# Gates and 1/Z at the branch outputs, one PSUM accumulation per half image, and seam work placed in the next image's tiles

**Trace summary.** The page is one execution under the profiler, slowest core; times in us unless marked ns, Lnnn a source line. Parts: engine busy times, 40 slices in busy tenths (PEclk is TensorE's granted clock), DMA queues, the critical chain, the costliest instruction groups (busy, mean ns, idle before and its releaser), DMA issues.

```text
span 791.0 us, 16898 instructions
## 1 busy us (share of the span) xinstructions
PE 657.4 (83%) x5198; PEld 497.5 (63%) x5198; DVE 518.3 (66%) x1757; ACT 427.1 (54%) x1259; POOL 236.0 (30%) x341
## 2 busy tenths in 40 slices
PE   2998999995999997889998687776879868979972
PEld 1684686663577655548664455543778757979971
DVE  4208678858977966887895678779766323554433
ACT  1228725555843563773355375335757545968851
POOL 3100142002024542004353200515243544533540
PEclk9999999997999999799999877857999979999995
DMA  8200000001000010000003700021014222253214
GB/s 304 105 0 28 2 6 1 2 1 54 0 3 5 25 32 27 1 0 5 2 28 94 202 1 1 8 49 52 21 32 132 59 65 72 72 185 89 66 44 163
DMA packets 36331, 40.27 MB, mean 51 GB/s; under 512 B 12164, under 2 KB 27796, under 8 KB 35956
## 3 DMA queue, kind: packets, MB, share of 16 engines
q1 hardware_dynamic: 30388, 27.70, 12.0%
q0 software_dynamic: 4704, 9.40, 3.6%
q10 hardware_dynamic: 1152, 2.10, 0.7%
HBM read 25.87 MB, written 15.17 MB: 52 GB/s over the span
## 4 chain that ended last, share of the span: by engine, by line
DVE 38%; PE 37%; issue 7%; another core or an unknown queue 5%; POOL 3%; DVEq 3%; ACT 3%; DMA 3%; SPq 1%; POOLq 0%; ACTq 0%
DVE nmx L1195 6%; PE ps L1731 6%; PE ps L1671 5%; PE ps L1676 4%; DVE r_P L1205 4%; DVE t_tok L1320 3%; DVE x_tok L1180 3%; PE ps L2091 3%; PE ps L2109 3%; PE ps L1815 3%; DVEq L1573 2%; PE ps L1746 2%; DVE xwin L1579 2%; PE ps L1788 2%
## 5 line engine op out<-in xcount | busy, mean ns | idle before, releaser
L906 ACT ACTIVATE r_P<-ps,nmx 128x225 f32<-128x225 f32 (+1 forms) x192 | 86.1, 470 | 67.3 <-DVE nmx L1195 65.6
L1574 DVE TENSOR_TENSOR hv<-ps,x_sb 128x128 f32<-128x128 f32 x78 | 22.7, 291 | 96.1 <-remote 50.1
L758 POOL DMA_INDIRECT xs_d<-pay,pos x64 | 66.7, 1042 | 61.4 <-DVE r_P L1205 38.6
L1195 DVE TENSOR_REDUCE nmx<-ps 128x4 f32<-128x900 f32 (+1 forms) x64 | 73.3, 1154 | 4.1 <-PE ps L1788 3.4
L780 POOL DMA_INDIRECT z_d<-xhatT,xrow_room x54 | 51.8, 959 | 78.5 <-DVE xhatT L1586 60.9
L1671 PE MATMUL ps<-ident,r_P 128*128 128x128 f32 (+1 forms) x384 | 59.0, 300 | 16.5 <-DVE R L1220 11.9
L1671 PEld LDWEIGHTS ps<-ident,r_P 128*128 128x128 f32 (+1 forms) x384 | 49.3, 162 | 36.0 <-DVE r_P L1205 22.8
L2091 PE MATMUL ps<-xwin,wx_room 128*128 128x128 f32 x416 | 61.2, 291 | 4.8 <-issue 4.2
L682 POOL TENSOR_TENSOR rstd<-vpe,minus_half 128x8 f32<-128x8 f32 x8 | 13.3, 1666 | 167.8 <-DVE vpe L1139 167.8
L2091 PEld LDWEIGHTS ps<-xwin,wx_room 128*128 128x128 f32 x416 | 55.2, 205 | 7.3 <-issue 6.0
L732 POOL TENSOR_TENSOR r_gh<-r_gh,nmw 113x392 f32<-113x392 f32 (+1 forms) x20 | 15.5, 774 | 148.3 <-DVE nmw L1234 148.0
(11 more groups left out here) (233 smaller groups left out, 1488.4 us busy)
## 6 DMA issues: line engine op xcount, KB each, us to landing
xrow_room<-xs_d SPq DMA_DIRECT2D x54, 65.0 KB
x_sb<-x SPq DMA_DIRECT2D x4, 512.0 KB, 3.6
w_sb<-w1k SPq DMA_DIRECT2D x1, 2048.0 KB, 8.6
w_sb<-w1v SPq DMA_DIRECT2D x1, 2048.0 KB, 13.0
w_sb<-fw SPq DMA_DIRECT2D x1, 2048.0 KB, 9.3
w_sb<-fw SPq DMA_DIRECT2D x4, 512.0 KB, 9.7
r_vw<-z_d SPq DMA_DIRECT2D x8, 256.0 KB
kbdw<-z_d SPq DMA_DIRECT2D x8, 256.0 KB, 5.1
```

Of the source, the lines that this page charges most:

```text
L758: gp.indirect_dma_start(xs_d, bass.IndirectOffsetOnAxis(pos[:, NT * k + t:NT * k + t + 1], 0), pay[:, k, t, :], None).then_inc(scattered, 16)
L906: last = sc.activation(Pb[t % NRING][:, h, 0:m], bank(name)[:, (h % 2) * m:(h % 2) * m + m], ACT.Exp, bias=nmx[:, t % NRING, h:h + 1], acc ...
L1195: ve.tensor_reduce(nmx[:, t % NRING, :].rearrange("p (a h) -> p a h", a=2), v.rearrange("p a (h m) -> p a h m", h=2), AX.X, ALU.max, negat ...
```

**Old kernel.**

| | before |
|---|---|
| time, median of 3 runs | 764.18 us (763.24 to 765.53) |
| span of the profiled execution | 791.0 us |
| TensorE matmul busy | 657.4 us (83%) |
| VectorE busy | 518.3 us (66%) |
| ScalarE busy | 427.1 us (54%) |
| GpSimd busy | 236.0 us (30%) |
| chain that ended last | VectorE 38%, TensorE 37%, issue 7% |

**Computes.**

```python
# cmp: attention of every token to 225 compressed blocks; slc: to 256 tokens of 16 chosen blocks; win: in 7x7 windows
out_cmp = (softmax(q_c @ kch.T * SCALE) @ vch) @ proj_cmp_w + proj_cmp_b        # 4 heads of 32
out_slc = (softmax(q_s @ ksh.T * SCALE) @ vsh) @ proj_slc_w + proj_slc_b
out_win = window_attn(x) @ win_proj_w + win_proj_b
g = sigmoid(gelu(xs @ gate_w1 + gate_b1) @ gate_w2 + gate_b2)                   # 3 gates per token
x = x + g[..., 0:1] * out_cmp + g[..., 1:2] * out_slc + g[..., 2:3] * out_win
...
t = t + sum over the top 2 of 8 experts of weight * FFN_e(layernorm(t))
```

**Modification.** The sums Z of the selected branch are kept per tile, and its probabilities stay undivided; VectorE multiplies 1/Z by the gate into a tensor by tokens, TensorE transposes it, ScalarE copies it out, and the copy of the branch output out of PSUM becomes a multiplication by it. The compressed and the window outputs are multiplied by their gates, likewise transposed to channels, where they leave PSUM. The three projections and the three biases (a product with the transposed gates) of a half image are accumulated in one PSUM bank, and one addition to the image replaces the combination. The first half is done in the last selected tile. Window keys, compressed values and gates, selected queries, the row variances, normalisation and payload move from the seam into the next image's compressed tiles, and the work that stood there moves to later tiles. The diff, cut to its core:

```diff
@@ -246,14 +251,17 @@
 def compressed_extras(b, t):
 
     h, prev = b + 1, b - 1
-    following = {0: ("xt0", "xt1"), 5: ("xh0", "xh1"), 6: ("kc0", "kc1"), 7: ("vc0", "vc1")}
-    before_it = {1: ("tt0", "tt1"), 3: ("rt",), 8: ("rk",)}
-    own = {2: ("qw0", "vw0"), 3: ("vw1",), 4: ("qw1",), 8: ("qw2",), 9: ("vw2",), 10: ("vw3",)}
+    following = {3: ("xt0", "xt1"), 6: ("xh0", "xh1"), 8: ("kc0", "kc1"), 9: ("vc0", "vc1")}
+    before_it = {2: ("tt0", "tt1"), 3: ("rt",), 9: ("rk",)}
+    late_head = {0: ("gv", "kw0"), 1: ("kw1",), 4: ("kw2",)}
+    own = {1: ("vw0",), 4: ("gc0", "gc1"), 5: ("qs0", "qs1", "qw0"), 6: ("qw1",), 7: ("vw1", "qw2"),
+           8: ("gb",), 10: ("vw2", "vw3", "gw0", "gw1")}
     names = [f"Oc0@{b}"] if t == O_LAG + 1 else []
     if h < B:
         names += [f"{n}@{h}" for n in following.get(t, ())]
     if prev >= 0:
         names += [f"{n}@{prev}" for n in before_it.get(t, ())]
+        names += [f"{n}@{b}" for n in late_head.get(t, ())]
     return names + [f"{n}@{b}" for n in own.get(t, ())]
...
@@ -903,8 +923,9 @@
                 act.wait_ge(max_ready, b * 2 * NT + (NT if s == "s" else 0) + t + 1)
                 for h in range(HEADS):
                     name = f"S{s}{t}{'ab'[h // 2]}@{b}"
+                    total = Z[:, t % NRING, h:h + 1] if s == "c" else Zs[:, t, h:h + 1]
                     last = sc.activation(Pb[t % NRING][:, h, 0:m], bank(name)[:, (h % 2) * m:(h % 2) * m + m], ACT.Exp,
-                                         bias=nmx[:, t % NRING, h:h + 1], accum_out=Z[:, t % NRING, h:h + 1])
+                                         bias=nmx[:, t % NRING, h:h + 1], accum_out=total)
                     if h % 2:
                         last.then_inc(read_sem(name), 1)
 
...
@@ -1172,20 +1211,27 @@
 
                 dve.wait_ge(gate_exp_ready, h + 1)
                 link(ve.tensor_scalar(ge[:, :, :], ge[:, :, :], 1.0, None, ALU.add))
-                link(ve.reciprocal(gtok[:, :, :], ge[:, :, :]))
-
-            def gated_bias(b, i):
-
-                for t in range(NT):
-                    last = ve.scalar_tensor_tensor(
-                        out=x_tok[b % 2][:, t, :], in0=rows[:, ROW_PROJ + C * i:ROW_PROJ + C * i + C],
-                        scalar=gtok[:, t, i:i + 1], in1=x_tok[b % 2][:, t, :], op0=ALU.mult, op1=ALU.add)
-                link(last)
-
-            def branch_output(b, s, i, dst):
-                name = f"O{s}{i}@{b}"
+                ve.reciprocal(gtok[:, :, :], ge[:, :, :]).then_inc(gates_ready, 1)
+                dve.wait_ge(gates_ready, h + 1)
+
+            def selected_scales(b, i):
+
+                q = slice(HT * i, HT * i + HT)
+                dve.wait_ge(*copied(f"Ss{HT * i + HT - 1}b@{b}"))
+                link(ve.reciprocal(rZs[:, q, :], Zs[:, q, :]))
+                ve.tensor_tensor(z_by_token(i).rearrange("p (t h d) -> p t h d", t=HT, h=HEADS),
+                                 rZs[:, q, :].unsqueeze(3).to_broadcast([128, HT, HEADS, HD]),
+                                 gtok[:, q, 1:2].unsqueeze(3).to_broadcast([128, HT, HEADS, HD]), ALU.mult)\
+                  .then_inc(rzs_ready, 1)
+
+            def branch_output(b, s, i):
+
+                name, scale = f"O{s}{i}@{b}", f"{'gc' if s == 'c' else 'zs'}{i}@{b}"
+                dst, by = (ocT, g_cmp) if s == "c" else (osT, z_slc)
+                dve.wait_ge(*copied(scale))
                 dve.wait_ge(*filled(name))
-                ve.tensor_copy(dst[:, 512 * i:512 * i + 512], bank(name)).then_inc(read_sem(name), 1)
+                ve.tensor_tensor(dst[:, 512 * i:512 * i + 512], bank(name), by[:, 512 * i:512 * i + 512], ALU.mult)\
+                  .then_inc(read_sem(name), 1)
 
             def maxima(b, s, t, m):
 
@@ -1196,12 +1242,12 @@
                                  v.rearrange("p a (h m) -> p a h m", h=2), AX.X, ALU.max, negate=True)\
                   .then_inc(max_ready, 1)
 
-            def divide(b, s, t, m):
-
-                dve.wait_ge(*copied(f"S{s}{t}b@{b}"))
+            def divide(b, t):
+
+                dve.wait_ge(*copied(f"Sc{t}b@{b}"))
                 link(ve.reciprocal(rZ[:, t % NRING, :], Z[:, t % NRING, :]))
                 for h in range(HEADS):
-                    v = Pb[t % NRING][:, h, 0:m]
+                    v = Pb[t % NRING][:, h, 0:NB]
                     last = ve.tensor_scalar(v, v, rZ[:, t % NRING, h:h + 1],
                                             None, ALU.mult)
                 last.then_inc(prob_ready, 1)
...
@@ -1249,10 +1295,12 @@
                 dve.wait_ge(*filled(name))
                 for w in range(4 * q, min(4 * q + 4, NWIN)):
                     r0, nr, c0, ncol = window(w)
-                    last = ve.tensor_scalar(
-                        owT[:, :].rearrange("p (r c) -> p r c", c=W)[:, r0:r0 + nr, c0:c0 + ncol],
-                        bank(name)[:, WTOK * (w % 4):WTOK * (w % 4) + WTOK]
-                        .rearrange("p (r c) -> p r c", r=WS)[:, 0:nr, 0:ncol], col("bv_w"), None, ALU.add)
+                    last = ve.scalar_tensor_tensor(
+                        out=owT[:, :].rearrange("p (r c) -> p r c", c=W)[:, r0:r0 + nr, c0:c0 + ncol],
+                        in0=bank(name)[:, WTOK * (w % 4):WTOK * (w % 4) + WTOK]
+                        .rearrange("p (r c) -> p r c", r=WS)[:, 0:nr, 0:ncol], scalar=col("bv_w"),
+                        in1=g_win.rearrange("p (r c) -> p r c", c=W)[:, r0:r0 + nr, c0:c0 + ncol],
+                        op0=ALU.add, op1=ALU.mult)
                 last.then_inc(read_sem(name), 1)
 
             def top_blocks(b):
...
@@ -1307,24 +1355,18 @@
                     out=vselT[:, :].rearrange("p (k i) -> p k i", i=NPOS), in0=kflip[:, :, 1, :],
                     scalar=col("m1"), in1=khalf[:, :, :], op0=ALU.mult, op1=ALU.add).then_inc(vselT_ready, 1)
 
-            def combine(b, q):
-
-                if b > 0 and q == 0:
+            def image_half(b, j):
+
+                if b > 0 and j == 0:
 
                     dve.wait_ge(t_stored, 16 * b)
-                for i in range(3):
-                    for t in (2 * q, 2 * q + 1):
-                        name = f"pj{t}@{b}"
-                        if i == 0:
-                            dve.wait_ge(*filled(name))
-                        last = ve.scalar_tensor_tensor(
-                            out=t_tok[:, t, :], in0=bank(name)[:, C * i:C * i + C],
-                            scalar=gtok[:, t, i:i + 1], in1=(t_tok if i else x_tok[b % 2])[:, t, :],
-                            op0=ALU.mult, op1=ALU.add)
-                        if i == 2:
-                            last.then_inc(read_sem(name), 1)
-                    if i < 2:
-                        link(last)
+                name, q = f"pj{j}@{b}", slice(HT * j, HT * j + HT)
+                dve.wait_ge(*filled(name))
+                ve.tensor_tensor(t_tok[:, q, :].rearrange("p t c -> p (t c)"), bank(name),
+                                 x_tok[b % 2][:, q, :].rearrange("p t c -> p (t c)"), ALU.add)\
+                  .then_inc(read_sem(name), 1)
+                dve.wait_ge(*copied(name))
+                row_sums(t_tok, range(HT * j, HT * j + HT), t_ready if j and b + 1 < B else None)
 
             def router_logits(b):
 
...
@@ -1430,33 +1472,43 @@
                     if t < NT:
                         maxima(b, "c", t, NB)
                     if 1 <= t <= NT:
-                        divide(b, "c", t - 1, NB)
+                        divide(b, t - 1)
                     if 0 <= t - C_LAG < NT:
                         first_chunk(b, "c", t - C_LAG)
 
-                    if t == 1 and h < B:
+                    if t == 0 and prev >= 0:
+                        row_variances(EPS_T)
+                        compressed_values_and_gates(b)
+                    if t == 1 and prev >= 0:
+                        dve.wait_ge(*filled(f"xh1@{b}"))
+                        normalised(2 * prev + 2, t_tok, xt_tok, xt_ready)
+                    if t == 2 and prev >= 0:
+                        payload(prev)
+                    if t == 3 and prev >= 0:
+                        gates(b)
+                    if t == 3 and h < B:
                         for i in range(2):
                             dve.wait_ge(*copied(f"xt{i}@{h}"))
                         row_sums(x_tok[h % 2])
-                    if t == 2 and h < B:
+                    if t == 4 and h < B:
                         row_variances(EPS_C)
-                    if t == 3 and h < B:
+                    if t == 4 and prev >= 0:
+                        router_logits(prev)
+                    if t == 5 and h < B:
                         if prev >= 0:
                             dve.wait_ge(*filled(f"tt1@{prev}"))
                         normalised(2 * b + 1, x_tok[h % 2], xhat_tok, xhat_tok_ready)
-                    if t == 3 and prev >= 0:
-                        router_logits(prev)
-                    if t == 4 and prev >= 0:
+                    if t == 5 and prev >= 0:
```

(234 more changed lines are left out.)

98 lines of the change are left out of this document (53 added, 45 removed).

**After the run.** Run time went down by 1.7%.

The changed kernel takes 750.58 us (median of 4 runs, 749.96 to 754.60) where the kernel before takes 764.32: a ratio of 0.9827 (95% interval 0.9802 to 0.9853). It is 13.7 us faster. That lies inside the range of 716 to 758 us, but it is only half of the 27 us that were forecast.

What follows compares the result with a forecast made beforehand. VectorE and TensorE were taken to bound the selected tiles, serial steps the seam. Three times -9 us net less 1 us of waits (-24), and -6 in the last image, gave 764 - 30 = 734, shaded to 737 us, range 716 to 758.

Steps and rivals of the forecast that it cites:

- Selected tiles -3 us and seam -15 us, three times: Middle images: selected tiles fall from 33.70 to 30.8 us, the seam behind them from 31.70 to about 16.7.
- starting point: Times before the change taken for each middle image: 33.70 us in selected tiles and 31.70 in the seam.
- TensorE gains 4 us an image: Added transposes and bias products were estimated to give TensorE 4 us more work per image.
- end point: Times forecast after the change per middle image: 30.8 us in selected tiles, about 16.7 in the seam.
- Three groups taken off VectorE are worth 27.9 us an image: VectorE loses division (11.4 us), gated biases (8.2) and combination (8.3) per image; some 4 us are put back.
- The selected tiles come down to TensorE's work, and VectorE's saving counts no further: Selected tiles of middle images: the stage shortens only to TensorE's work, 33.70 to 30.8 us.
- The first image was given no term: The sum held a term for middle images, taken three times, and the last image's gain, nothing separate for the first.
- The moved work costs about 9 us and 1 us of waits in the compressed tiles: Compressed tiles: moved work adds some 8 us on VectorE and TensorE, about +9 us, plus 1 us new waits.
- The last image gains 6 us: Last image, with no next tiles to load, gains about 6 us.
- The strongest way to slower: Compressed tiles: eleven more fills through two spare banks stall TensorE, +22 us in three images, 776 us; slower chance 0.10.
- the shading to 737 us: The summed forecast of 734 us was raised to 737 us for terms that fall short.

**Why the prediction was wrong.**

The main cause: selected tiles and seam gained 38.0 us where 54 had been summed, 18 in each of three images, and the first image, which had no term, lost 6.7 us. The stretch did come down to TensorE's own work, as forecast: it takes 49.3 us in each of the three images, with TensorE busy for 48.5. But before the change it had taken 60.1, 60.5 and 65.3 us. The sum started from the longest of these for all three, and it left out the work that the change itself gives TensorE.

- *Selected tiles -3 us and seam -15 us, three times.* This step failed, and in its starting point most. Measured were -10.8, -11.2 and -16.0 us. The rows were the third image's, 65.4 us, and were taken for all three: 10.3 us of the shortfall. The third image alone has the table of the first expert batch on VectorE, 2.7 us, and a lower granted clock of TensorE, 0.92 against 0.95 and 0.97.
- *TensorE gains 4 us an image.* This stood in the prediction and was put at nothing in the sum. The end point was forecast at 47.4 us and came out at 49.3, 5.7 us too much in three images. With the bias products taken off TensorE and the biases added by VectorE as before the change, the stretch went from 49.3 to 46.8 us in every image and the kernel from 750.6 to 738.9 us, although VectorE got 6.0 us more to do per image. The bias product was a bad exchange: VectorE had 28 us to spare in that stretch, TensorE 0.8. That the end point came so near is in part luck. TensorE's 21.69 us in the seam had been read at a granted clock of 0.84, and after the change the stretch ran at 1.00. With nothing moved and the biases on VectorE, TensorE was busy for 50.55 us of the third image's stretch at 1.00, with eight transposes more, where it had been 52.54 at 0.92.
- *Three groups taken off VectorE are worth 27.9 us an image.* This was count times mean duration. By the busy times of the same groups (28.3 us for 96, 26.2 for 96 and 19.5 for 64 operations) they are worth 23.3, since neighbours overlap (96 times 342 ns would be 32.8 us, and 26.2 are busy). VectorE's busy time fell by 19.6 us an image, where 23.9 were forecast after some 4 put back. The sum did not use this number.
- *The selected tiles come down to TensorE's work, and VectorE's saving counts no further.* Right. From the first to the eighth maxima the first image took 23.57 us in place of 26.11, with TensorE busy all the time. With only the gated biases left out of the kernel before, the first two images' stretch fell by 0.6 and 1.7 us, since TensorE needs 3.77 us for each tile. It fell by 6.0 and 6.5 us in the third image, where VectorE had the table too, and in the last, where TensorE has no next image's value layer and was busy for only 18.64 of 26.43 us.
- *The first image was given no term.* It went from 65.9 to 74.5 us up to its selected tiles, and the opening gave back 1.9: 6.7 us. Its own moved work is only the selected queries. The rest are transposed gates and an order of tiles laid out to make room for a seam that it does not have: behind the last maxima TensorE had 15.46 us of work in place of 10.84. With the old order in that image alone it took 68.5 us, and the kernel 2.8 us less, 6.1 us where the biases were on VectorE.
- *The moved work costs about 9 us and 1 us of waits in the compressed tiles.* The size came out: 9.7, 11.1 and 4.7 us in the three later images, 25.5 against 30 in all. But the move alone cost 7.3, 8.0 and 2.6 us there; the other 2.4, 3.1 and 2.1 us are the new arithmetic, which the sum had not put there. All in all the move only shifted time: with the same arithmetic and nothing moved the kernel took 748.0 us, against 749.2 and 750.6 with it. It paid 23.9 us in the compressed tiles of four images for 21.5 us in three seams.
- *The last image gains 6 us.* Right in kind, 8.6 us measured in its last stretch.
- *The strongest way to slower*, TensorE waiting at the two spare banks, 22 us an image, did not come: 11.1 us at most, and taking three fills out of the last of these tiles gained nothing (734.4 against 732.9 us).

The sum: 30 us were added up before the shading to 737 us, and the traces show 14.4. Of the 15.6 us between, the starting point makes 10.3, the end point 5.7 and the first image 6.7; 4.5 us less paid in the compressed tiles and 2.6 us more from the last image go the other way. The gain of the change is that of its arithmetic as a whole, 1/Z and gates at the outputs and projections accumulated in one bank; of its parts only the bias products were taken apart, and they cost time. With the biases left on VectorE and the first image in its old order the kernel takes 732.9 us, ratio 0.9580. The move pays in the later images then: with the biases on VectorE, the kernel with nothing moved took 738.8 us, and the one with the move in the three later images alone (and the next image's transposes one tile earlier) 733.4.

The Trainium skill, page Perfetto Trace Analysis, section Identifying the Most-Contended Engine, says that matmul busy share does not tell how close a kernel is to its roofline, and points to the achieved share of peak arithmetic and to the weight loads' share instead. The two busy shares do differ in this trace (98% and 66% of 49.3 us). To see that a stretch follows TensorE's instructions, the matmul share and the absence of waits sufficed: with 2.5 us less of TensorE's busy time the stretch was 2.5 us shorter.

**What to carry to other kernels.**

Take the base of a sum from every repetition of a stage, not from one; here one of three carried work of its own. For each stage, and each repetition of it, write down the busy time of the second busiest engine: work taken from the first counts only down to it, and work handed to it is paid in full. A move of work from a gap into a pipelined stage is paid by every repetition that has the new order, also by one that had no gap.

**What the runs showed of the hardware.**

A product with very few rows cost as much here as a deep one of as many columns. The bias product is 12 rows deep; the scores are 64 deep and their two halves lie on different rows. TensorE's timeline of the changed kernel, first image's seam and selected tiles:

```profile
145.31 1.13 PE L1830 MATMUL ps<-kbd,qTs 64*128 64x512 f32 x4
...
170.95 1.12 PE L1930 MATMUL ps<-bias_sb,gT 12*128 12x512 f32 x2
...
172.32 0.39 PE L1933 MATMUL ps<-proj_sb,owT 128*128 128x128 f32 x2
172.55 0.39 PE L1933 MATMUL ps<-proj_sb,ocT 128*128 128x128 f32 x2
```

One bias product (two instructions, 512 columns) takes 1.05 us to the next start; a projection at full depth takes 0.23 us for 128 columns, so four of them, 512 columns, 0.92. Four score instructions of 512 columns take 1.06 us to the next start, about as long as the two of the bias product, so halves on different rows overlap. The Trainium skill, page TensorE: Matmul & The Clock Gate, section Back-to-back issue gap, gives the gap of a single product, apart from a stream of weight loads, by the number of columns alone. These rows agree in that, 1.05 us for 12 rows beside 0.92 for 128, with times of their own.

TensorE's mean granted clock was 0.95, 0.97 and 0.92 in the three stretches of selected tiles and seam before the change, where it was busy for 80 to 87% of the time, and 1.00, the upper of its two levels (2.4 GHz) throughout, in those of the changed kernel, where it was busy for 98%. The same four products of 512 columns took 1.72 us in the second image's seam before the change and 2.99 in the third's, where the clock had fallen for a time.
